# The edge pass of a graph transformer: nine quads of gathered rows, and another order of queries, feed-forward products, first product and carried maxima

## The chip, the cores and the metric

The kernel runs as one program on one core of a Trainium2 chip. The metric is the device time of one execution in microseconds (us), median over runs. The engines of the core work side by side, each through its own list of instructions: PE (TensorE, matrix products), DVE (VectorE), ACT (ScalarE), POOL (GpSimd, here the issuer of gathers) and SP (SyncE, here the issuer of plain DMAs). They wait for each other through semaphores.

## The reference, cut to what matters

Two layers of a graph network run over 3,125 nodes of 256 features and 100,000 edges sorted by target; all in f32. The change lies in the second layer's attention over edges and, mixed into the same stage for cover, the first half of a feed-forward block of the linear-attention branch:

```python
ep = ef @ We + be
scores = jnp.einsum('ehd,ehd->eh', q[dst], k[src] + ep[:, None, :]) * scale
scores = scores * ew[:, None]
m = jax.ops.segment_max(scores, dst, num_segments=n)
ex = jnp.exp(scores - m[dst])
s = jax.ops.segment_sum(ex, dst, num_segments=n)
out = jax.ops.segment_sum((ex / s[dst])[:, :, None] * v[src], dst, num_segments=n)
...
ff = jax.nn.relu(x @ W1 + b1) @ W2 + b2
```

## The kernel before

`stage_flash` is the edge pass. The edges lie in 832 chunks of 128; 16 chunks are a **window** (`NW` = 52 windows), 4 chunks a **quad** (`G` = 4 quads a window). A row that is gathered for an edge holds the key (256) and, per head, the value and a one (264), 520 numbers in all.

POOL gathers the rows of a chunk by the source number, one indirect DMA a chunk, into a ring of 32 chunk places (8 quads, two windows) in `sh.store`. Before it gathers a quad it waits (`hold`) until PE has summed the quad that lay in the place 8 quads earlier.

All engines run through `windows`, which calls `body(s, a, ffn)`: `s` is the window whose **s**cores are made, `a` the window before it, whose scores are already there and which is now **a**ggregated, and `ffn` half of one of 25 tiles of the feed-forward block. The order inside a body is written out by hand on each engine:

- For `s`, quad by quad: ACT makes a 0/1 matrix (`place`), PE brings the queries of the target nodes to the edges with it (`ask`, 12 products, into the one PSUM buffer `query`), DVE adds the edge features to the gathered keys (`add`), multiplies with the queries (`mult`) and sums per head (`reduce`); at the window's end `scale` makes `scaled`. A query buffer is free again when its `mult` is done. PE needs the numbers of the tiles for its addresses: `tile_numbers` loads them into registers (line 2965), 8 at a time.
- For `a`: PE transposes `scaled` (3122); DVE scans it for running maxima of each node within a chunk row (`within`, 3330 to 3334, result `z`); PE collects the chunk rows' ends (`ends`, 3138); DVE scans across them (`across`, 3340 to 3347, the last writes `fall`); PE spreads the carried maxima (`carried`, 3144 and 3145); DVE raises the maxima by them (`lower`, 3352 and 3357); PE turns scores minus maxima back (`pt`, 3157 to 3159); ACT takes the exponential (3246); DVE rescales the node sums (`rescale`, 3365) and weighs the values (`weigh`, 3370); ACT makes membership matrices (`belong`), PE sums the values by node (`collect`, 3107, and `fold`, 3114), and ACT stores the sums (`keep`, 3221).
- For `ffn`: PE makes 16 products `up` (3131), ACT rectifies them (3236), PE makes 8 products `down` (3151), and every second body DVE adds the result to a row of `work` (3411), at the end of the body.

The order on PE at the start of a body is: transposition, `up`, tile numbers, `ends`, `ask(s, 0)`, `carried`, `down`, `pt`, `ask(s, 1)`, tile numbers, `collect` and so on. On DVE: `add(s, 0)`, `within`, `across`, `add(s, 1)`, `lower`, `mult(s, 0)`, `rescale`, `weigh` twice, `mult(s, 1)` and so on. On ACT: `place`, rectify, `belong(a, 0)`, `diag` (a scaled 8x8 identity that `pt` needs), exponential.

`sh.work` (25 tiles of 256) is stored away to `work_d` before the pass, in five parts; its first 14 tiles then hold three rows in work, the second weight, the hidden rows and the input rows; 11 tiles lie idle. At the pass's end SP calls all of it back in one DMA, then `xn`, once the last window but one is summed.

Of the kernel before, what the change touches and what calls it, by code (L numbers as in the profile page):

```python
# [1823 lines left out]
def stage_ffg(nc, sh):  # L1824
# [3 lines left out]
    with ExitStack() as ctx:  # L1828
# [33 lines left out]
        with nc.Block() as block:  # L1862
# [81 lines left out]
            def _(dve):  # L1944
# [34 lines left out]
                dve.wait_ge(sh.work_back, 16)  # L1979
# [882 lines left out]
def stage_flash(nc, sh, w1, w2, b1, bo, alpha):  # L2862
# [6 lines left out]
    with ExitStack() as ctx:  # L2869
# [12 lines left out]
        spare = sh.work[:, :, :].rearrange("p t f -> p (t f)")  # L2882
        W2_AT, HIDDEN_AT, XT_AT, END = 3 * D, 3 * D + 2 * FB * D, 3 * D + 2 * FB * D + FB * P, 3 * D + 2 * FB * D + FB * P + KB * P
        used = sum(a * D < END for a, e in BACK)
        work = spare[:, 0:3 * D].rearrange("p (q f) -> p q f", q=3)
# [39 lines left out]
        gathered = sh.met  # L2925
# [35 lines left out]
        work_stored = [sem(f"work_stored{q}") for q in range(3)]  # L2961

# [19 lines left out]
        with nc.Block() as block:  # L2982
            @block.sync
            def _(sp):
# [60 lines left out]
                sp.dma_start(sh.work[:, :, :], sh.work_d).then_inc(sh.work_back, 16)  # L3045
                sp.wait_ge(sums_done, 2 * WI + WI * (NW - 1))
                sp.dma_start(sh.xn[:, :, :], sh.xn2_d).then_inc(sh.xn_back, 16)

            @block.gpsimd
            def _(pool):  # L3050
# [3 lines left out]
                def gather(w, p):  # L3054
                    for g in range(G):
                        hold(pool, sums_done, WI * w + (2 * g + 2), pool_ticks)
                        for k in range(4):
                            s = p * WS + 4 * g + k
                            c = WS * w + 4 * g + k
                            pool.indirect_dma_start(ring[:, s, :], None, sh.kv_d,  # L3060
                                                    bass.IndirectOffsetOnAxis(ap=sh.src_of[:, c:c + 1], axis=0)
                                                    ).then_inc(gathered[p][g], 16)

                for i in range(0, NW // 2):
                    for p in range(2):
                        gather(2 * i + p, p)
# [10 lines left out]
            def _(pe):  # L3077
# [20 lines left out]
                def collect(a, n):  # L3098

                    g = n // 2  # L3100
                    pe.wait_ge(member_ready, G * a.at + (g + 1))
                    pe.wait_ge(pv_ready, G * a.at + (g + 1))
                    if n < 2:
                        pe.wait_ge(added, WI * a.at + (n + 1))
                    for k in range(SUBS):
                        c = n % 2 * SUBS + k
                        pe.matmul(sums[:, n % 3, 0:W], member[:, g % 2, c, :], ring[:, a.side * WS + 4 * g + c, HI_],  # L3107
                                  start=(k == 0), stop=False)
# [8 lines left out]

                def body(s, a, ffn):
                    if a is not None:
                        pe.wait_ge(scaled_ready, a.at + 1)  # L3120
                        pe.wait_ge(exp_ready, a.at + 1)
                        pe.transpose(st, scaled[:, :], sh.ident[:, :]).then_inc(st_ready, 1)
                    if ffn is not None:
# [4 lines left out]
                        for m in range(FB):  # L3128
                            for k in range(KB):
                                c = (half * FB + m) * P  # L3130
                                last = pe.matmul(up[:, m * P:(m + 1) * P], w1_s[:, k, c:c + P], xt_s[:, k, :],
                                                 start=(k == 0), stop=(k == KB - 1))
                        last.then_inc(up_ready, 1)
                    if s is not None:
                        ask_tiles = tile_numbers(pe, s)
# [4 lines left out]
                    if s is not None:  # L3140
                        ask(s, 0, ask_tiles)
                    if a is not None:
# [3 lines left out]
                                  start=False, stop=True).then_inc(carry_ready, 1)  # L3146
                    if ffn is not None:
# [6 lines left out]
                    if a is not None:  # L3154
                        pe.wait_ge(p_ready, a.at + 1)
                        pe.wait_ge(diag_ready, a.at + 1)
                        pe.matmul(pt[:, 0:P], sh.ident[:, :], scaled[:, :], start=True, stop=False)
                        pe.matmul(pt[:, 0:P], top, minus[:, :], start=False, stop=True)
                        pe.matmul(pt[:, P:P + H], steps[:, a.side, 4 * WS:4 * WS + P], diag[:, :], start=True, stop=True
                                  ).then_inc(back_ready, 1)  # L3160
                    if s is not None:
                        ask(s, 1, ask_tiles)
# [28 lines left out]
            def _(act):  # L3191
# [32 lines left out]
                def body(s, a, ffn):  # L3224
# [3 lines left out]
                    if s is not None:  # L3228
                        place(s, 1)
                    if ffn is not None:  # L3230
# [8 lines left out]
                    if a is not None:  # L3239
                        belong(a, 0)  # L3240
                        tiles = tile_numbers(act, a)
                        act.wait_ge(chain_ready, a.at + 1)
                        act.activation(diag[:, :], sh.ident[0:H, 0:H], ACT.Copy, scale=fall[:, 0:1]).then_inc(diag_ready, 1)
                        act.activation(run[:, 0:1], run[:, WS:WS + 1], ACT.Copy)
# [25 lines left out]
            def _(dve):  # L3270
# [22 lines left out]
                def key_rows(s, g):  # L3293
                    return ring[:, s.side * WS + 4 * g:s.side * WS + 4 * g + 4, LO]

                def add(s, g):
                    dve.wait_ge(gathered[s.side][g], 64 * s.turn)
# [668 lines left out]
```

## Time and profile before

| what | value |
|---|---|
| median of 3 runs | 3592.3 us (3589.28 to 3593.52) |
| the profiled execution's own time | 3588.76 us |
| its span | 3587.0 us |
| busy in the span | PE 82%, PEld 62%, DVE 58%, ACT 48%, POOL 55% |
| granted TensorE clock, mean | 0.892 |

PE is the row of matrix products, PEld that of weight loads, which overlap them. A line such as L3107 is a line of the kernel. In a timeline a row has the start, the duration, the engine, the line, the operation, what is written from what, how many instructions were merged, and in brackets how long the engine stood idle before it and who ended that. Buffers are named by the tile they lie in: the ring shows as `store`, `hidden` and the feed-forward's inputs as `work`.

### The profile page before, as it was taken

Reading aid. Unit: us, or ns where it says so; the run is one execution under the profiler, and the core shown is the slowest. Engines: PE = TensorE matmul, PEld = TensorE weight load, DVE = VectorE, ACT = ScalarE, POOL = GpSimd, SP = SyncE. Lnnn points to the kernel's source line nnn. Section 1 sums busy time; section 2 is a strip of 40 time slices with the busy share of each in tenths; the row PEclk is TensorE's granted clock in tenths of the full one; section 3 lists DMA queues with packets and bytes.
Section 4 is the critical chain, followed back from the end, with each engine's and each line's share of the span. In section 5 each row is a group of like instructions: output and inputs, shape, how many; then the busy total and the mean of one; then the engine's idle time right before and its main releaser. Section 6 shows DMA issues by size and latency. Waiting matters only on the chain. (4 is left out here: it accounts for less than half of the span.)

```text
span 3587.0 us, 53395 instructions
## 1 busy us (share of the span) xinstructions
PE 2944.4 (82%) x13712; PEld 2216.5 (62%) x13712; DVE 2074.2 (58%) x4446; ACT 1735.2 (48%) x4098; POOL 1963.3 (55%) x1876
## 2 busy tenths in 40 slices
PE   2777768777777689959848999999999999889898
PEld 2455545555554578736436777777777777656565
DVE  6343333333333610056658989999999999843515
ACT  2444333333334222224336767777777777652423
POOL 3777777777774345402016777777777777530010
PEclk8788786878878689979869999999999999989899
DMA  6555555555552157642047888888888888610001
GB/s 162 146 149 147 143 149 146 153 148 141 148 140 63 37 187 217 199 171 78 12 151 225 230 234 235 233 230 237 235 235 235 230 241 231 201 68 0 27 0 36
DMA packets 362145, 560.74 MB, mean 156 GB/s; under 512 B 173242, under 2 KB 231571, under 8 KB 361445
## 3 DMA queue, kind: packets, MB, share of 16 engines
q0 software_dynamic: 113216, 348.74, 34.0%
q1 hardware_dynamic: 240774, 196.75, 18.5%
q10 hardware_dynamic: 7887, 12.11, 1.0%
q8 instruction: 116, 1.90, 0.2%
q14 instruction: 152, 1.25, 0.1%
HBM read 500.11 MB, written 58.48 MB: 156 GB/s over the span
## 5 line engine op out<-in xcount | busy, mean ns | idle before, releaser
L3060 POOL DMA_INDIRECT store<-kv_d,src_of x832 | 906.5, 1089 | 332.3 <-issue 248.2
L860 POOL DMA_INDIRECT agg_rows<-xn_d,src_of x832 | 793.0, 953 | 268.3 <-issue 243.1
L1033 PE MATMUL agg_sums<-agg_rows,agg_member 128*128 128x257 f32 x1664 | 570.4, 488 | 279.0 <-issue 140.3
L873 ACT ACTIVATE agg_rows<-agg_rows,weight_of 128x256 f32<-128x256 f32 x832 | 374.7, 500 | 614.2 <-DMA agg_rows<-xn_d,src_of 613.4
L1033 PEld LDWEIGHTS agg_sums<-agg_rows,agg_member 128*128 128x128 f32 x1664 | 367.4, 241 | 437.3 <-issue 190.2
L924 DVE TENSOR_TENSOR acc<-acc,agg_sums 128x257 f32 x416 | 176.4, 424 | 585.6 <-PE agg_sums L1033 570.8
L3107 PE MATMUL flash_sums<-store,flash_member 128*128 128x264 f32 x1664 | 427.6, 390 | 31.0 <-DVE store L3370 23.6
L3107 PEld LDWEIGHTS flash_sums<-store,flash_member 128*128 128x128 f32 x1664 | 313.4, 191 | 95.3 <-issue 44.0
L3301 DVE TENSOR_TENSOR store<-store,flash_ep 128x1024 f32<-128x1024 f32 x208 | 253.9, 1221 | 45.6 <-DMA store<-kv_d,src_of 29.8
L3114 PE MATMUL flash_sums<-acc,ident 128*128 x832 | 269.5, 406 | 1.8 <-ACT acc L3221 1.6
L3212 ACT ACTIVATE flash_member<-lane,lane_of 128x128 f32<-128x128 f32 x832 | 264.1, 395 | 0.0
L3370 DVE TENSOR_TENSOR store<-store,flash_pa 128x1056 f32<-128x1056 f32 x208 | 261.1, 1277 | 0.0
L3221 ACT ACTIVATE acc<-flash_sums 128x264 f32 x416 | 158.3, 380 | 206.6 <-PE flash_sums L3114 206.5
L3308 DVE TENSOR_TENSOR store<-store,flash_query 128x1024 f32<-128x1024 f32 x208 | 252.5, 1214 | 3.1 <-PE flash_query L3095 3.1
L3093 PE MATMUL flash_query<-q,flash_mem_t 128*128 x832 | 230.4, 277 | 26.1 <-DVE store L3308 13.6
L3312 DVE TENSOR_REDUCE flash_dots<-store 128x32 f32<-128x1024 f32 x208 | 247.9, 1212 | 1.8
L3094 PE MATMUL flash_query<-q,flash_mem_t 128*128 x832 | 230.5, 277 | 0.0
L3095 PE MATMUL flash_query<-early,flash_mem_t 128*128 x832 | 230.4, 277 | 0.0
L915 DVE TENSOR_SCALAR agg_member<-lane,lane_of 128x128 f32<-128x128 f32 x832 | 178.7, 303 | 9.5 <-issue 0.6
L3114 PEld LDWEIGHTS flash_sums<-acc,ident 128*128 128x128 f32 x832 | 137.6, 190 | 59.0 <-issue 47.3
L1817 DVE TENSOR_TENSOR moe_y<-moe_down,moe_b 128x512 f32<-128x512 f32 x32 | 22.1, 692 | 244.0 <-PE moe_down L1655 244.0
L3203 ACT ACTIVATE flash_mem_t<-flash_goal,minus_row 128x512 bf16<-128x512 bf16 x208 | 148.0, 712 | 20.3 <-PE flash_query L3095 13.7
(493 smaller groups left out, 5039.3 us busy)
## 6 DMA issues: line engine op xcount, KB each, us to landing
moe_w<-in_L_ffn_W_dram SPq DMA_DIRECT2D x64, 512.0 KB
agg_feats<-in_ef_t_dram SPq DMA_DIRECT2D x208, 128.0 KB
flash_goal<-goal_d SPq DMA_DIRECT2D x52, 512.0 KB, 5.4
agg_rows<-xn_d,src_of POOLq DMA_INDIRECT x832, 2.8
ep_d<-agg_ep SPq DMA_DIRECT2D x52, 256.0 KB
store<-kv_d,src_of POOLq DMA_INDIRECT x832, 5.1
flash_ep<-ep_d SPq DMA_DIRECT2D x416, 32.0 KB
flash_flags<-flags_d SPq DMA_DIRECT2D x416, 32.0 KB
```

The source lines that it names most:

```text
L860: pool.indirect_dma_start(rows[:, q, 0:D], None, sh.xn_d, bass.IndirectOffsetOnAxis(ap=sh.src_of[:, c:c + 1], axis=0)).then_inc(gathered[u ...
L873: act.activation(rows[:, q, 0:D], rows[:, q, 0:D], ACT.Copy, scale=sh.weight_of[:, bass.ds((UI * i + u) * SUBS + k, 1)]).then_inc(weighted, 1)
L1033: last = pe.matmul(sums[:, j % 4, 0:W], member[:, c % (2 * BI * SUBS), :], rows[:, c % NB, :], start=(c % SUBS == 0), stop=(c % SUBS == SU ...
L3060: pool.indirect_dma_start(ring[:, s, :], None, sh.kv_d, bass.IndirectOffsetOnAxis(ap=sh.src_of[:, c:c + 1], axis=0)).then_inc(gathered[p][ ...
L3094: pe.matmul(to, hot, sh.q_parts[:, bass.ds(t, 1), D:2 * D], start=False, stop=False)
L3107: pe.matmul(sums[:, n % 3, 0:W], member[:, g % 2, c, :], ring[:, a.side * WS + 4 * g + c, HI_], start=(k == 0), stop=False)
L3114: pe.matmul(sums[:, n % 3, 0:W], sh.ident[:, :], sh.acc[:, bass.ds(tiles[n], 1), :, :].rearrange("p a h v -> p (a h v)"), start=False, sto ...
L3212: act.activation(member[:, g % 2, k, :], sh.lane[:, :], ACT.Abs, scale=-1.0, bias=sh.lane_of[:, bass.ds(WS * a.at + (4 * g + k), 1)])
L3301: dve.tensor_tensor(r, r, ep[:, s.side, 4 * g:4 * g + 4, :].unsqueeze(2).to_broadcast([P, 4, H, DH]), ALU.add).then_inc(add_done, 1)
L3308: dve.tensor_tensor(r, r, query[:, :].rearrange("p (k f) -> p k f", k=4), ALU.mult).then_inc(mult_done, 1)
L3312: dve.tensor_reduce(dots[:, g * 4 * H:(g + 1) * 4 * H].rearrange("p (k h) -> p k h", h=H), key_rows(s, g).rearrange("p k (h d) -> p k h d" ...
L3370: dve.tensor_tensor(r, r, e.unsqueeze(3).to_broadcast([P, 4, H, VW]), ALU.mult).then_inc(pv_ready, 1)
```

## The change

- The ring gets a ninth quad place: the idle tiles of `sh.work` from tile 14 on. Quads go round all nine places in turn (`quad`), each with a semaphore of its own, and POOL's `hold` waits for the quad 9 back. Before the first use of the ninth place POOL waits for the five stores of `work`.
- SP calls `work` back in two parts: 14 tiles where all of it was called, the other 11 behind `xn` when the last window is summed. The reader in a later stage waits for both.
- On PE the tile numbers and `ask(s, 0)` go in front of `up`; `up` is split, 8 products before `ends` and 8 after; `ask(s, 1)` and `pt` go in front of `down`.
- On DVE `mult(s, 0)` and `add(s, 1)` change places around `lower`.
- On ACT rectifying goes behind `belong(a, 0)`, the tile numbers and `diag`.

```diff
@@ -1976,7 +1976,7 @@
-                dve.wait_ge(sh.work_back, 16)
+                dve.wait_ge(sh.work_back, 32)
                 for g, tiles in GROUPS:
@@ -2880,8 +2880,12 @@
         spare = sh.work[:, :, :].rearrange("p t f -> p (t f)")
+        RING = 2 * G + 1
         W2_AT, HIDDEN_AT, XT_AT, END = 3 * D, 3 * D + 2 * FB * D, 3 * D + 2 * FB * D + FB * P, 3 * D + 2 * FB * D + FB * P + KB * P
+        QUAD_AT = -(-END // D) * D
         used = sum(a * D < END for a, e in BACK)
+        places = [ring[:, 4 * q:4 * q + 4, :] for q in (4, 0, 1, 2, 3, 5, 6, 7)]
+        places.append(spare[:, QUAD_AT:QUAD_AT + 4 * KV].rearrange("p (k c) -> p k c", c=KV))
         work = spare[:, 0:3 * D].rearrange("p (q f) -> p q f", q=3)
@@ -2960,6 +2964,9 @@
+        def quad(w, g):
+            return places[(G * w.at + g) % RING]
+
         def tile_numbers(eng, w):
@@ -3042,28 +3049,31 @@
                     sp.wait_ge(work_stored[q], 16 * len(range(q, NT, 3)))
-                sp.dma_start(sh.work[:, :, :], sh.work_d).then_inc(sh.work_back, 16)
+                sp.dma_start(sh.work[:, 0:QUAD_AT // D, :], sh.work_d[:, 0:QUAD_AT // D, :]).then_inc(sh.work_back, 16)
                 sp.wait_ge(sums_done, 2 * WI + WI * (NW - 1))
                 sp.dma_start(sh.xn[:, :, :], sh.xn2_d).then_inc(sh.xn_back, 16)
+                sp.wait_ge(sums_done, 2 * WI + WI * NW)
+                sp.dma_start(sh.work[:, QUAD_AT // D:NT, :], sh.work_d[:, QUAD_AT // D:NT, :]).then_inc(sh.work_back, 16)
...
-                def gather(w, p):
-                    for g in range(G):
-                        hold(pool, sums_done, WI * w + (2 * g + 2), pool_ticks)
-                        for k in range(4):
-                            s = p * WS + 4 * g + k
-                            c = WS * w + 4 * g + k
-                            pool.indirect_dma_start(ring[:, s, :], None, sh.kv_d,
-                                                    bass.IndirectOffsetOnAxis(ap=sh.src_of[:, c:c + 1], axis=0)
-                                                    ).then_inc(gathered[p][g], 16)
-
-                for i in range(0, NW // 2):
-                    for p in range(2):
-                        gather(2 * i + p, p)
+                def gather(n):
+                    if n >= RING:
+                        hold(pool, sums_done, 2 * WI + 2 * (n - RING) + 2, pool_ticks)
+                    if n == RING - 1:
+                        for part in sh.work_out:
+                            pool.wait_ge(part, 16)
+                    for k in range(4):
+                        c = 4 * n + k
+                        pool.indirect_dma_start(places[n % RING][:, k, :], None, sh.kv_d,
+                                                bass.IndirectOffsetOnAxis(ap=sh.src_of[:, c:c + 1], axis=0)
+                                                ).then_inc(gathered[n % RING], 16)
+
+                for n in range(G * NW):
+                    gather(n)
                 pool.wait_ge(sh.bias_in, 32)
@@ -3104,7 +3114,7 @@
                         c = n % 2 * SUBS + k
-                        pe.matmul(sums[:, n % 3, 0:W], member[:, g % 2, c, :], ring[:, a.side * WS + 4 * g + c, HI_],
+                        pe.matmul(sums[:, n % 3, 0:W], member[:, g % 2, c, :], quad(a, g)[:, c, HI_],
                                   start=(k == 0), stop=False)
@@ -3115,35 +3125,48 @@
+                def raise_rows(half, some):
+                    for m in some:
+                        for k in range(KB):
+                            c = (half * FB + m) * P
+                            last = pe.matmul(up[:, m * P:(m + 1) * P], w1_s[:, k, c:c + P], xt_s[:, k, :],
+                                             start=(k == 0), stop=(k == KB - 1))
+                    return last
+
                 def body(s, a, ffn):
...
                         pe.transpose(st, scaled[:, :], sh.ident[:, :]).then_inc(st_ready, 1)
+                    if s is not None:
+                        ask_tiles = tile_numbers(pe, s)
+                        ask(s, 0, ask_tiles)
                     if ffn is not None:
...
                         pe.wait_ge(hidden_ready, 2 * i + (half + 1))
-                        for m in range(FB):
-                            for k in range(KB):
-                                c = (half * FB + m) * P
-                                last = pe.matmul(up[:, m * P:(m + 1) * P], w1_s[:, k, c:c + P], xt_s[:, k, :],
-                                                 start=(k == 0), stop=(k == KB - 1))
-                        last.then_inc(up_ready, 1)
-                    if s is not None:
-                        ask_tiles = tile_numbers(pe, s)
+                        raise_rows(half, range(0, FB // 2))
                     if a is not None:
...
                                   ).then_inc(ends_ready, 1)
-                    if s is not None:
-                        ask(s, 0, ask_tiles)
+                    if ffn is not None:
+                        raise_rows(half, range(FB // 2, FB)).then_inc(up_ready, 1)
                     if a is not None:
...
                                   start=False, stop=True).then_inc(carry_ready, 1)
+                    if s is not None:
+                        ask(s, 1, ask_tiles)
+                    if a is not None:
+                        pe.wait_ge(p_ready, a.at + 1)
+                        pe.wait_ge(diag_ready, a.at + 1)
+                        pe.matmul(pt[:, 0:P], sh.ident[:, :], scaled[:, :], start=True, stop=False)
+                        pe.matmul(pt[:, 0:P], top, minus[:, :], start=False, stop=True)
+                        pe.matmul(pt[:, P:P + H], steps[:, a.side, 4 * WS:4 * WS + P], diag[:, :], start=True, stop=True
+                                  ).then_inc(back_ready, 1)
                     if ffn is not None:
@@ -3151,15 +3174,6 @@
                         last.then_inc(down_ready, 1)
-                    if a is not None:
-                        pe.wait_ge(p_ready, a.at + 1)
-                        pe.wait_ge(diag_ready, a.at + 1)
-                        pe.matmul(pt[:, 0:P], sh.ident[:, :], scaled[:, :], start=True, stop=False)
-                        pe.matmul(pt[:, 0:P], top, minus[:, :], start=False, stop=True)
-                        pe.matmul(pt[:, P:P + H], steps[:, a.side, 4 * WS:4 * WS + P], diag[:, :], start=True, stop=True
-                                  ).then_inc(back_ready, 1)
-                    if s is not None:
-                        ask(s, 1, ask_tiles)
                     if a is not None:
@@ -3227,6 +3241,12 @@
                         place(s, 1)
+                    if a is not None:
+                        belong(a, 0)
+                        tiles = tile_numbers(act, a)
+                        act.wait_ge(chain_ready, a.at + 1)
+                        act.activation(diag[:, :], sh.ident[0:H, 0:H], ACT.Copy, scale=fall[:, 0:1]).then_inc(diag_ready, 1)
+                        act.activation(run[:, 0:1], run[:, WS:WS + 1], ACT.Copy)
                     if ffn is not None:
@@ -3237,11 +3257,6 @@
                     if a is not None:
-                        belong(a, 0)
-                        tiles = tile_numbers(act, a)
-                        act.wait_ge(chain_ready, a.at + 1)
-                        act.activation(diag[:, :], sh.ident[0:H, 0:H], ACT.Copy, scale=fall[:, 0:1]).then_inc(diag_ready, 1)
-                        act.activation(run[:, 0:1], run[:, WS:WS + 1], ACT.Copy)
                         act.wait_ge(back_ready, a.at + 1)
@@ -3291,10 +3306,10 @@
                 def key_rows(s, g):
-                    return ring[:, s.side * WS + 4 * g:s.side * WS + 4 * g + 4, LO]
+                    return quad(s, g)[:, :, LO]
...
                 def add(s, g):
-                    dve.wait_ge(gathered[s.side][g], 64 * s.turn)
+                    dve.wait_ge(gathered[(G * s.at + g) % RING], 64 * ((G * s.at + g) // RING + 1))
                     if g == 0:
@@ -3376,11 +3391,11 @@
                     if s is not None:
-                        add(s, 1)
+                        mult(s, 0)
                     if a is not None:
...
                     if s is not None:
-                        mult(s, 0)
+                        add(s, 1)
                     if a is not None:
```

## Rows read from the trace of the kernel before

**Rows 1.** Busy time by stretch: stretch, length, PE, PEld, DVE, ACT, POOL, granted clock, DMA share, GB/s:

```profile
2000.00:3000.00 1000.00, 949.70 (x5613) 763.48 (x5614) 918.92 (x1250) 724.13 (x1816) 738.31 (x676) 1.00 0.81 234
3100.00:3200.00 100.00, 74.06 (x334) 54.78 (x333) 64.20 (x163) 58.51 (x153) 20.52 (x8) 0.86 0.32 118
```

**Rows 2.** Line 3320, stretch 1880 to 3110: count, durations in ns, first and last start:

```profile
L3320 DVE SCALAR_TENSOR_TENSOR flash_scaled<-flash_dots,weight_of x51: 372/374/378, 1901.0 to 3087.5; 128x128 f32<-128x128 f32 x51
```

**Rows 3.** Timeline of one window, and the starts of the next two:

```profile
2402.59 0.33 PE L3122 MATMUL flash_small<-ident,flash_scaled 128*128 128x128 f32 x1
...
2402.75 1.96 PE L3131 MATMUL flash_up<-work,store 128*128 128x128 f32 x16
...
2404.51 0.19 DVE L3334 TENSOR_TENSOR flash_z<-flash_own,flash_ahead_top 128x32 f32<-128x32 f32 x1
...
2404.75 0.23 PE L3138 MATMUL flash_small<-flash_z,flash_row_head 128*8 128x32 f32 x2
...
2404.96 0.28 PE L3093 MATMUL flash_query<-q,flash_mem_t 128*128 x1
2405.02 0.23 DVE L3340 TENSOR_TENSOR_SCAN flash_run<-flash_steps,flash_run,flash_small 8x16 f32<-8x16 f32 x1 [0.32 <-PE flash_small L3138]
...
2405.59 0.20 DVE L3347 TENSOR_SCALAR flash_fall<-flash_run,flash_back 8x1 f32<-8x1 f32 x1
...
2406.27 1.23 DVE L3301 TENSOR_TENSOR store<-store,flash_ep 128x1024 f32<-128x1024 f32 x1 [0.49 <-DMA store<-kv_d,src_of]
2406.31 0.31 PE L3144 MATMUL flash_small<-flash_bar,ident 128*128 128x32 f32 x2
...
2406.88 1.99 PE L3151 MATMUL flash_down<-work 128*128 128x256 f32 x8
...
2407.67 0.78 DVE L3357 SCALAR_TENSOR_TENSOR flash_ahead_top<-flash_flags,flash_sides,flash_ahead_top 128x128 f32<-128x128 f32 x2
...
2408.36 1.21 DVE L3308 TENSOR_TENSOR store<-store,flash_query 128x1024 f32<-128x1024 f32 x1
...
2408.71 0.38 PE L3157 MATMUL flash_small<-flash_scaled,ident 128*128 128x128 f32 x2
...
2409.67 0.28 ACT L3246 ACTIVATE flash_pa<-flash_small 128x136 f32<-128x136 f32 x1 [1.55 <-PE flash_small L3159]
2409.82 0.28 PE L3093 MATMUL flash_query<-q,flash_mem_t 128*128 x1 [0.19 <-DVE store L3308]
...
2410.09 0.43 DVE L3365 TENSOR_TENSOR acc<-acc,flash_pa 128x264 f32 x1 [0.52 <-ACT flash_pa L3246]
...
2410.45 2.42 DVE L3370 TENSOR_TENSOR store<-store,flash_pa 128x1056 f32<-128x1056 f32 x2
...
2425.98 0.33 PE L3122 MATMUL flash_small<-ident,flash_scaled 128*128 128x128 f32 x1 [0.23 <-DVE flash_scaled L3320]
...
2449.70 0.33 PE L3122 MATMUL flash_small<-ident,flash_scaled 128*128 128x128 f32 x1 [0.24 <-DVE flash_scaled L3320]
```

**Rows 4.** Who waited for whom, DVE, stretch 1960 to 3050: us, times, longest:

```profile
DVE store L3301 <- DMA store<-kv_d,src_of: 22.3, 38, 2.4
```

**Rows 5.** PE's sequencer in that window, by line: ns, first and last start:

```profile
L3127 PEldq EVENT_SEMAPHORE  x1: 51/51/51, 2402.6 to 2402.6; - x1
...
L2965 PEldq TENSOR_LOAD <-tile_id x1: 597/597/597, 2402.8 to 2402.8; - x1
```

**Rows 6.** Groups of instructions, POOL, stretch 1960 to 3050: busy, mean ns, idle before:

```profile
L3060 POOL DMA_INDIRECT store<-kv_d,src_of x736 | 805.8, 1095 | 286.5 <-issue 218.6 <-PE flash_sums L3114 67.9
```

**Rows 7.** Timeline of the end of the pass:

```profile
3091.58 0.32 SPq L3045 DMA_DIRECT2D work<-work_d  x1
...
3105.70 1.23 DVE L3301 TENSOR_TENSOR store<-store,flash_ep 128x1024 f32<-128x1024 f32 x1 [5.32 <-DMA store<-kv_d,src_of]
...
3141.41 0.71 PE L3114 MATMUL flash_sums<-acc,ident 128*128 x2
...
3148.85 2.08 PE L3501 MATMUL ao_prod<-ao_wo,ao_at 128*128 128x256 f32 x4
```

**Rows 8.** DMA issues, stretch 3080 to 3180: size, us from issue to landing:

```profile
work<-work_d SPq DMA_DIRECT2D x1, 3200.0 KB, 13.9
```

More of the change, by code:

```diff
@@ L2924, in stage_flash @@
         weights_in = sem("weights_in")
-        gathered = sh.met
+        gathered = sh.met[0] + sh.met[1] + [sh.met_spare]
         goal_in = [sem(f"goal_in{p}") for p in range(2)]
@@ L3367, in weigh @@
                 def weigh(a, g):
-                    r = ring[:, a.side * WS + 4 * g:a.side * WS + 4 * g + 4, HI_].rearrange("p k (h v) -> p k h v", h=H)
+                    r = quad(a, g)[:, :, HI_].rearrange("p k (h v) -> p k h v", h=H)
                     e = pa[:, 0:P].rearrange("p (h j) -> p j h", h=H)[:, 4 * g:4 * g + 4, :]
@@ L3811, in build @@
         sh.met = [[ctx.enter_context(nc.semaphore(f"met{p}{g}")) for g in range(WS // 4)] for p in range(2)]
+        sh.met_spare = ctx.enter_context(nc.semaphore("met8"))
         sh.x_in = ctx.enter_context(nc.semaphore("x_in"))
```

## The prediction, made before the result was known

> **What bounds the kernel now.** I read the page's slices first: the edge pass is the stretch from about 1,860 to 3,145 us. The view of busy time by stretch [rows 1] shows its steady part: between 2,000 and 3,000 us PE is busy 949.7 of 1,000 us and DVE 918.9, at granted clock 1.00. Two engines are nearly full, so what counts is who waits for whom inside one window. The line of the scaled scores [rows 2] gives the rhythm: 50 periods lie between its first start there, 1901.0, and its 51st and last, 3087.5, so 1186.5 / 50 = 23.73 us each.
>
> Then I walked one window in the timeline [rows 3]. Take as t = 0 the transposition of the scores, 2402.59. DVE turns them into running maxima and has `z` at 2404.51 + 0.19 = t 2.11. PE's `ends` follows at t 2.16. DVE's `across` starts at t 2.43 and ends with `fall` at 2405.59 + 0.20, t 3.20. `add(s, 1)` should come next; it starts at t 3.68, 0.49 late, and the row names the gather. That is the wait which the ninth quad aims at. In the stretch 1960 to 3050 it makes 22.3 us in 38 of 46 windows [rows 4]. But look at what comes behind: `lower` ends near t 5.86 (2407.67 + 0.78), while PE is in the `down` products until about 2406.88 + 1.99, t 6.28, and `pt` starts at t 6.12, the moment their pipeline lets it. `pt` waited for PE, not for DVE. From `pt` it is 0.96 to the exponential (2409.67) and 0.42 more to `rescale` (2410.09, t 7.50), before which DVE stands 0.52 although `mult(s, 0)` had ended at t 6.98. So the usual 0.49 for the gather is covered by PE; without it DVE would stand longer before `rescale`. After `rescale` DVE has one instruction at the back of the other until the next scores: the next transposition is at 2425.98, 15.89 later. Thus a window is (time of `rescale`, 7.50) + 15.89 = 23.39. The next one, whose start holds the `down` addition on DVE, is 2449.70 - 2425.98 = 23.72. Their mean is 23.555; the remaining 23.73 - 23.555 = 0.175 I put down to windows in which the gather is so late that PE doesn't cover it.
>
> So the question for each edit is: what does it do to the time of `rescale`, counted from the transposition?
>
> **The order on PE before `ends`.** Before, 16 `up` products stand between transposition and `ends`, and `z` ends last by 0.05 us. After, in front of `ends` come: the tile numbers' load, `ask(s, 0)`, and 8 `up` products.
> - The load is one PE sequencer instruction, `TENSOR_LOAD`, 0.597 us in this window, started at 2402.8 [rows 5]: 0.2 after the transposition starts, behind which it stands in program order. Now it is hidden under 1.96 us of queued `up` products. After the change only the 0.33 of the transposition is queued ahead of it. It ends between t 0.61 (if it starts with the transposition) and t 0.81 (if it starts where it does now). From a satisfied wait to the first `ask` product it is 0.21 (`ends` 2404.75 to 2404.96). First product of `ask(s, 0)`: t 0.82 to 1.02. I take 0.90.
> - `ask(s, 0)` takes 1.35 (2404.96 to `carried`, 2406.31).
> - 8 of 16 `up` products: the 16 take 1.96 with the last one's own 0.28, so (1.96 - 0.28) / 15 = 0.112 apart, 8 are 0.90.
> `ends` then starts at t 0.90 + 1.35 + 0.90 = 3.15, not 2.16. `z` (t 2.11, or some 0.3 later with the `down` addition in front) no longer matters, so both kinds of windows become alike.
>
> **From `ends` to `rescale`.** Before: 5.34 (t 2.16 to 7.50). After: `across` begins 0.27 behind `ends` and lasts 0.77; then `mult(s, 0)`, whose query rows were ready at t 2.3, 0.08 for the drain and 1.21; PE's `ask(s, 1)` begins 0.25 after the multiplication ends (2409.57 to 2409.82), because the query buffer is one, and takes 1.35; only behind it stands `pt`: 0.96 to the exponential and 0.42 to `rescale`. Sum 0.27 + 0.77 + 0.08 + 1.21 + 0.25 + 1.35 + 0.96 + 0.42 = 5.31. So moving `down` (1.99) off this chain gains nothing: `ask(s, 1)` and its wait for the multiplication have its place. `carried` and the other 8 `up` products run under `across` and the multiplication; `lower` and `add(s, 1)` (0.98 + 1.22 after the multiplication) end about 0.9 before `rescale`, so the gather's wait, moved some 2.7 us later and given a quad of lead, is gone, and what is late next is the exponential. `rescale` at t 3.15 + 5.31 = 8.46.
>
> **Behind `rescale`.** The order on DVE is untouched: 15.89. `down`, now between `pt` and `collect`, starts near t 7.9 and ends by 9.9; `collect` waits for the first `weigh`, 0.36 + 1.21 after `rescale`, t 10.0: covered, and if it weren't, 0.1 to 0.2. The rectified hidden rows on ACT come behind `diag`, ready near t 6, two before `down` wants them. Period: 8.46 + 15.89 = 24.35, against 23.73: +0.62. For 50 periods +31.0 us. Its bounds: `ends` at t 3.34 (load as late as now, `ask` 0.07 slower from a cold queue) gives +0.81, +40; the load wholly hidden gives `ends` at t 0.16 + 0.21 + 1.35 + 0.90 = 2.62, period 23.82, +0.09, +4.5.
>
> **Gathers and ends of the pass.** POOL's 736 gathers cost 1.095 + 0.39 us each, of which 67.9 / 736 = 0.09 is waiting for a free place [rows 6]; 16 of them need at most 16 x 1.39 = 22.3 us without that, less than 24.35, so with nine quads it runs ahead. The last window of additions now stands 5.32 us for rows [rows 7], behind the 3,200 KB of `work` that are called back at 3091.58. With a quad of lead these gathers are issued some 5 us sooner and 14 / 25 of the reload is in their way: -5.3, or 0 if they still queue. The second part of the reload, 11 / 25 of a transfer that takes 13.9 us, is some 6.1 us [rows 8] from the last fold's end on (3141.41 + 0.71); the output weights are called behind it, and PE uses them at 3148.85: +1, bounds 0 and +6. The wait for all five stores of `work` stands before POOL's 33rd gather, 32 x 1.39 = 44 us into the pass, and the stores were issued before the pass: 0, and no gain can come of it. Sum: +31.0 - 5.3 + 1.0 = +26.7 on the profiled 3588.76, 3615.5. That execution was 3.5 below the median of the three runs, 3592.3; the same step on the median is **3619.0 us**, +0.74%.
>
> **A rule that would change the sum.** In the trace the wait and load instructions behind a waiting transposition begin with it, not sooner: the `EVENT_SEMAPHORE` of line 3127, whose conditions are old by then, starts at 2402.6 and the load at 2402.8, both after the scores, which PE had stood for [rows 3, 5]. The Trainium skill (Advanced Engine Details and Errata, Sequencer Loop) says that an engine instruction is pushed into the engine's queue to wait there for its semaphores, and that others can be read meanwhile. By that rule the load would run while the transposition still waits, the case "hidden" above: +4.5 instead of +31. These rows speak against it for this engine.
>
> **Rivals.**
> - *Load hidden* (0.16): +4.5, and -5.3 + 1 at the end: about 3592, no difference, between 3586 and 3597. For it: now, too, the load runs while products that stand before it are still to come (2402.8 to 2403.4, `up` until 2404.71); against it: that it begins only with the transposition [rows 5]. The rule of the Trainium skill above would bring it about.
> - *The gather's wait was the bound* (0.12), the case on the other side: if `rescale` follows `add(s, 1)` and not PE, taking 22.3 / 46 = 0.485 a window away gives -24.2, with the end -5.3: 3563. It decides if `ends` comes no later than now and `pt` no later than DVE is done. For it: 38 waits of 46; against it: the 0.52 before `rescale`, with DVE idle and PE in `down`.
> - *The lead is not enough* (0.06): the DMA engines, busy 0.81, bring the quads as late as before. The window is then still 24.35, as the addition has 2.7 us more, but the 5.32 at the end stays: 3624.
> - *Clock* (0.04): PE stands longer at two places a window. At the clock of the stretch 3100 to 3200, 0.86 [rows 1], PE's 0.95 x 23.73 = 22.5 us of work would need 26.2 and bind: +2.4 a window, above 3700. Against it: 1.00 over the whole 1,000 us.
> - *Forecast* (0.62): 3607 to 3633, from 0.4 (the load starts with the transposition, and 0.1 more is saved in the queue) to 0.8 a window, with the bounds of the end.
>
> **Range and chances.** 3588 to 3634 holds the forecast, the missing lead and most of the hidden load, about 0.81. A difference under 0.2% (7.2 us) can't be told from none here. Slower: 0.62 + 0.06 + 0.04 = 0.72; same 0.12 and faster 0.04 of the hidden load; faster by the gathers 0.12, so 0.16 in all.
>
> **What would show it.** After: `ends` 3.0 to 3.4 us behind the transposition (2.16 now), with PE idle some 0.5 behind the transposition; no wait of the additions for rows; the wait of `across` for `ends` about 1.2 a window and that of `rescale` for the exponential about 0.9; PE idle about 0.8 between `carried` and `ask(s, 1)`; a rhythm of 24.35. I'd be wrong if the load started before the scores were there, if the waiting moved to a third place behind `rescale` (then the 15.89 is the failing term), or if the granted clock fell.

## The result, and the profile after

The changed kernel takes 3630.5 us (median of 4 runs, 3629.97 to 3634.29), the kernel before 3592.5 on the same chip (4 runs): the ratio is 1.0110, with a 95% interval from 1.0097 to 1.0124. That is 38 us slower, where 26.7 had been forecast. The profiled execution took 3630.6; its span grew by 41.8, from 3587.0 to 3628.8, more than the medians, since the profiled execution of the kernel before lies 3.5 below its median. Of all the executions told of here one lies far off, one of the four of kernel 5 below, at 6511 us: why isn't known, the median given for that kernel counts it (the other three have 3557.4) and its ratio leaves it out.

First the view of busy time by stretch of the changed kernel (columns as in [rows 1]):

```profile
2000.00:3000.00 1000.00, 924.90 (x5427) 740.78 (x5426) 888.45 (x1207) 699.46 (x1753) 732.10 (x654) 1.00 0.79 226
...
3130.00:3140.00 10.00, 6.11 (x36) 4.63 (x36) 6.95 (x16) 4.95 (x15) 6.25 (x6) 0.77 0.86 265
3140.00:3150.00 10.00, 9.40 (x37) 7.66 (x38) 7.72 (x8) 6.20 (x13) 0.00 (x0) 0.72 0.24 95
```

The clock is 1.00 as before, but PE and DVE have both lost work in 1,000 us, 25 and 30 us of it [rows 1]: in the same time they get through fewer windows. No engine became the bound; both wait more. The line of the scaled scores, now 3335, gives the rhythm of the same 50 periods:

```profile
L3335 DVE SCALAR_TENSOR_TENSOR flash_scaled<-flash_dots,weight_of x51: 372/373/377, 1901.4 to 3129.2; 128x128 f32<-128x128 f32 x51
```

It is (3129.2 - 1901.4) / 50 = 24.56 us where it was 23.73 [rows 2], and over the 50 periods (1227.8 against 1186.5) that makes 41.3 us: nearly all of the 41.8 by which the span grew. Then the timeline of one window:

```profile
2418.63 0.33 PE L3140 MATMUL flash_small<-ident,flash_scaled 128*128 128x128 f32 x1 [0.24 <-DVE flash_scaled L3335]
2419.48 0.28 PE L3103 MATMUL flash_query<-q,flash_mem_t 128*128 x1 [0.52 <-issue]
...
2420.55 0.19 DVE L3349 TENSOR_TENSOR flash_z<-flash_own,flash_ahead_top 128x32 f32<-128x32 f32 x1
...
2420.83 1.06 PE L3132 MATMUL flash_up<-work,store 128*128 128x128 f32 x8
2421.81 0.23 PE L3152 MATMUL flash_small<-flash_z,flash_row_head 128*8 128x32 f32 x2
...
2422.08 0.23 DVE L3355 TENSOR_TENSOR_SCAN flash_run<-flash_steps,flash_run,flash_small 8x16 f32<-8x16 f32 x1 [1.34 <-PE flash_small L3152]
...
2422.64 0.20 DVE L3362 TENSOR_SCALAR flash_fall<-flash_run,flash_back 8x1 f32<-8x1 f32 x1
2423.02 1.22 DVE L3323 TENSOR_TENSOR store<-store,flash_query 128x1024 f32<-128x1024 f32 x1 [0.18 <-issue]
...
2424.50 0.28 PE L3103 MATMUL flash_query<-q,flash_mem_t 128*128 x1 [0.83 <-DVE store L3323]
...
2425.12 1.22 DVE L3316 TENSOR_TENSOR work<-work,flash_ep 128x1024 f32<-128x1024 f32 x1
...
2425.84 0.39 PE L3166 MATMUL flash_small<-flash_scaled,ident 128*128 128x128 f32 x2
...
2426.80 0.28 ACT L3261 ACTIVATE flash_pa<-flash_small 128x136 f32<-128x136 f32 x1 [2.50 <-PE flash_small L3168]
...
2427.23 0.43 DVE L3380 TENSOR_TENSOR acc<-acc,flash_pa 128x264 f32 x1 [0.89 <-ACT flash_pa L3261]
```

Counted from the transposition (2418.63), `ask(s, 0)` begins at t 0.85, `ends` at t 3.18, while `z` had been there at t 2.11; `across` stands 1.34 for `ends`. `ask(s, 1)` begins at t 5.87, 0.26 after the multiplication has ended, `pt` follows it at t 7.21 and `rescale` at t 8.60. The addition at 2425.12 doesn't wait for rows at all. One line of PE's sequencer in this window tells why `ask(s, 0)` is late:

```profile
L2972 PEldq TENSOR_LOAD <-tile_id x1: 589/589/589, 2418.6 to 2418.6; - x1
```

The load of the tile numbers starts with the transposition, as assumed, in each of the steady windows 5 to 8 ns ahead of it. It ends at t 0.58, and 0.27 later the first product starts. The view of waits, stretch 1960 to 3050 (us, times, longest), puts sizes to it:

```profile
DVE flash_run L3355 <- PE flash_small L3152: 52.7, 44, 1.5
DVE acc L3380 <- ACT flash_pa L3261: 40.6, 45, 1.0
...
PE flash_query L3103 <- DVE store L3323: 32.7, 39, 0.9
...
PE flash_query L3103 <- issue: 23.2, 44, 0.6
```

The first two of these waits in the kernel before, in the same view:

```profile
DVE acc L3365 <- ACT flash_pa L3246: 28.6, 45, 0.9
...
DVE flash_run L3340 <- PE flash_small L3138: 14.7, 46, 0.3
```

DVE's wait for gathered rows (22.3 us in [rows 4]) is gone. In its place DVE stands 1.2 a window for `ends`, 0.3 before, and 0.9 for the exponential, 0.6 before. At the pass's end no addition waits for rows any more (5.32 in [rows 7]).

### The profile page after: what moved, and what is told of

Same layout as the page of the kernel before. It is cut to its first block and busy times, and to the rows that moved or that the text cites. A ratio compares the mean times of both kernels' runs of the same rounds, so it can differ in the third digit from the quotient of the medians.

```text
span 3628.8 us, 53389 instructions
## 1 busy us (share of the span) xinstructions
PE 2972.3 (82%) x13712; PEld 2236.0 (62%) x13712; DVE 2068.8 (57%) x4446; ACT 1734.7 (48%) x4098; POOL 1988.1 (55%) x1876
## 5 line engine op out<-in xcount | busy, mean ns | idle before, releaser
L3071 POOL DMA_INDIRECT store<-kv_d,src_of x740 | 827.9, 1119 | 304.3 <-issue 213.8
L3117 PE MATMUL flash_sums<-store,flash_member 128*128 128x264 f32 x1480 | 381.4, 391 | 14.9 <-issue 14.9
L3117 PEld LDWEIGHTS flash_sums<-store,flash_member 128*128 128x128 f32 x1480 | 279.5, 191 | 77.3 <-issue 31.5
L3316 DVE TENSOR_TENSOR store<-store,flash_ep 128x1024 f32<-128x1024 f32 x185 | 225.7, 1220 | 13.2 <-DMA flash_ep<-ep_d 13.2
L3323 DVE TENSOR_TENSOR store<-store,flash_query 128x1024 f32<-128x1024 f32 x185 | 225.1, 1217 | 11.3 <-issue 8.4
L3385 DVE TENSOR_TENSOR store<-store,flash_pa 128x1056 f32<-128x1056 f32 x185 | 231.0, 1267 | 0.0
L3327 DVE TENSOR_REDUCE flash_dots<-store 128x32 f32<-128x1024 f32 x185 | 221.3, 1215 | 1.6
L1023 PEld LDWEIGHTS agg_edge<-agg_we,agg_feats 128*128 128x128 f32 x832 | 142.8, 244 | 30.9 <-issue 11.0
```

The costliest lines, as they stand in the source:

```text
L3071: pool.indirect_dma_start(places[n % RING][:, k, :], None, sh.kv_d, bass.IndirectOffsetOnAxis(ap=sh.src_of[:, c:c + 1], axis=0)).then_inc( ...
L3117: pe.matmul(sums[:, n % 3, 0:W], member[:, g % 2, c, :], quad(a, g)[:, c, HI_], start=(k == 0), stop=False)
L3316: dve.tensor_tensor(r, r, ep[:, s.side, 4 * g:4 * g + 4, :].unsqueeze(2).to_broadcast([P, 4, H, DH]), ALU.add).then_inc(add_done, 1)
L3385: dve.tensor_tensor(r, r, e.unsqueeze(3).to_broadcast([P, 4, H, VW]), ALU.mult).then_inc(pv_ready, 1)
```

## The experiments

My theory: a window takes (time of `rescale` after the transposition) + 15.89, so only what stands on PE ahead of `ends` and ahead of `pt` counts. The rivals: the ring of nine quads costs something; the order of DVE does; PE's total work binds. Beside kernels 1, 2, 3 and 5 the kernel before took 3589.8 us, beside the others 3589.0; the ratios stand against these. Products are counted as the profile lists them: one f32 product of the program is two there, so that `range(0, FB // 2)` is four `down` products. This table, worked out from the timelines, shows means over the same 40 steady windows, us after the transposition; it is what the experiments are read by.

| kernel | time | `ends` | `pt` | `rescale` | from there to the next transposition | period |
|---|---|---|---|---|---|---|
| before | 3592.5 | 2.34 | 6.43 | 7.83 | 15.89 | 23.72 |
| changed | 3630.5 | 3.20 | 7.24 | 8.63 | 15.89 | 24.52 |
| 1 nine quads alone | 3580.0 | 2.32 | 6.30 | 7.68 | 15.89 | 23.57 |
| 2 order alone | 3629.4 | 3.20 | 7.24 | 8.63 | 15.89 | 24.52 |
| 3 load early | 3597.4 | 2.56 | 6.60 | 7.99 | 15.89 | 23.88 |
| 4 `pt` first | 3678.8 | 3.19 | 6.63 | 8.12 | 17.47 | 25.59 |
| 5 `down` split, nine quads | 3558.9 | 2.33 | 5.72 | 7.20 | 15.89 | 23.09 |
| 6 changed, mended | 3570.6 | 2.56 | 6.08 | 7.49 | 15.89 | 23.38 |
| 7 `down` split, eight quads | 3582.2 | 2.39 | 6.12 | 7.61 | 15.90 | 23.51 |

The changed period is 0.80 longer, and the loss lies ahead of `ends`: there it is 0.86 more, while from `ends` to `rescale` it is 0.06 less (5.43, before 5.49).

**1. Nine quads alone.** The kernel before with the ninth quad (ring, its waits, the reload in two parts), all orders as before:

```diff
+        RING = 2 * G + 1
+        def quad(w, g):
+            return places[(G * w.at + g) % RING]
...
+                for n in range(G * NW):
+                    gather(n)
```

> The kernel before with nine quad places alone, all orders as before. Chain theory (the time of rescale is set by PE's order, the gather's wait is covered but for 0.175 us a window): rhythm 23.56 us, 3592.5 - 8.7 - up to 5.3 at the end = 3579 to 3584. If the wait for rows was the bound: 3563. If the ninth place itself costs the time of the whole change: near 3630.

It took 3580.0 us, ratio 0.9966 (0.9954 to 0.9979). The ring is a gain by itself. In stretch 1960 to 3050 DVE's waits are now these two:

```profile
DVE acc L3375 <- ACT flash_pa L3256: 41.1, 46, 0.9
DVE flash_run L3350 <- PE flash_small L3148: 14.6, 46, 0.3
```

The wait for rows, 0.49 a window in [rows 4], has not become 0.49 of gain: the wait for the exponential has grown to 41.1 us in 46 windows, from 28.6 in 45 in the kernel before, some 0.27 a window: that part was covered by `down` on PE, as the prediction had said. The period fell by 0.15, about the 0.175 that it had put down to late gathers. And not all of the 0.49 was a wait for rows: in all 46 windows the addition still starts 0.12 behind `fall` though its rows are there:

```profile
2423.18 0.20 DVE L3357 TENSOR_SCALAR flash_fall<-flash_run,flash_back 8x1 f32<-8x1 f32 x1
2423.50 1.23 DVE L3311 TENSOR_TENSOR store<-store,flash_ep 128x1024 f32<-128x1024 f32 x1
```

**2. Order alone.** The changed kernel's orders on PE, ACT and DVE, with eight quads and one reload:

```diff
+                        ask_tiles = tile_numbers(pe, s)
+                        ask(s, 0, ask_tiles)
...
-                        add(s, 1)
+                        mult(s, 0)
                     if a is not None:
                         lower(a)
                     if s is not None:
-                        mult(s, 0)
+                        add(s, 1)
```

> The orders of the changed kernel with eight quad places as before. Chain theory: rhythm 24.5 us as in the changed kernel, because add(s, 1) now comes 2.7 us later and the rows are there without the ninth place; 3630, up to 3636 with the wait at the end of the pass. If the ninth place costs the time: near 3592.

3629.4 us, ratio 1.0099 (1.0082 to 1.0116): window for window the changed kernel. The order costs it all, and it alone already removes the wait for rows, of which one is left in the stretch 1960 to 3050:

```profile
DVE store L3306 <- DMA store<-kv_d,src_of: 0.2, 1, 0.2
```

So in the changed kernel the ninth quad has nothing left to do inside the windows: with the old order it is worth 9.7 us, with the new one nothing that the times show; only the last period is shorter (27.5 us, against 30.2 in this kernel, where the additions of the last window still stand 6.3 for rows).

**3. Load early.** The changed kernel with the load ahead of the transposition's waits, so that it runs under the last products of the window before:

```diff
                 def body(s, a, ffn):
+                    if s is not None:
+                        ask_tiles = tile_numbers(pe, s)
                     if a is not None:
                         pe.wait_ge(scaled_ready, a.at + 1)
...
-                        ask_tiles = tile_numbers(pe, s)
                         ask(s, 0, ask_tiles)
```

> The changed kernel with the load of the tile numbers for ask(s, 0) in front of the transposition's wait. Chain theory: the first product of ask(s, 0) comes at 0.37 instead of 0.85 us behind the transposition, ends 0.48 sooner, rhythm 24.49 - 0.48 = 24.01, 3630 - 24 = 3606. If the load's 0.59 us don't lie on the chain (the window is full elsewhere): 3630.

3597.4 us, ratio 1.0021 (1.0010 to 1.0032): 33 of the 38 us are back, more than I expected. The timeline shows why:

```profile
2407.01 0.32 PE L3142 MATMUL flash_small<-ident,flash_scaled 128*128 128x128 f32 x1
2407.24 0.28 PE L3103 MATMUL flash_query<-q,flash_mem_t 128*128 x1
```

`ask(s, 0)` comes 0.23 behind the transposition here (median 0.20), 0.65 sooner than at t 0.85. I had put the 0.21 from a satisfied wait to the first product behind the 0.16 after which the next product follows the transposition in [rows 3]; once the load is gone, the sequencer's wait for that product begins 0.02 behind the start of the transposition, and both pieces run side by side. Of the 0.86 that `ends` had lost, 0.64 was the load; the other 0.22 stays.

**4. `pt` first.** The changed kernel with `pt` ahead of `ask(s, 1)`:

```diff
-                    if s is not None:
-                        ask(s, 1, ask_tiles)
                     if a is not None:
                         pe.wait_ge(p_ready, a.at + 1)
...
+                    if s is not None:
+                        ask(s, 1, ask_tiles)
```

> The changed kernel with one thing moved: the products `pt` stand before `ask(s, 1)` on PE, not behind it. If the place of `ask(s, 1)` in the chain were all that costs, `pt` would begin when `lower` has ended, near t 6.6 instead of 7.22, `rescale` at t 7.95 instead of 8.60, the rhythm 23.85 and the time about 3598. The rival says that PE's own queue then binds: `ask(s, 1)` from t 7.4 to 8.8, all eight `down` products behind it until 10.8, while `collect` is wanted at t 9.65; DVE would stand behind `rescale` for about 1.1 us, the rhythm would be 24.75 and the time about 3643.

3678.8 us, ratio 1.0243 (1.0226 to 1.0260): slower than either theory said. `pt` did begin where `lower` ends (6.63) and `rescale` came 0.51 sooner, but the part behind grew to 17.47. Two windows that follow one another tell how; first the timeline of PE:

```profile
2401.82 0.49 PE L3164 MATMUL flash_small<-flash_scaled,ident 128*128 128x128 f32 x2 [1.59 <-DVE flash_ahead_top L3372]
...
2426.56 0.49 PE L3164 MATMUL flash_small<-flash_scaled,ident 128*128 128x128 f32 x2 [1.59 <-DVE flash_ahead_top L3372]
...
2428.08 0.27 PE L3105 MATMUL flash_query<-early,flash_mem_t 128*128 x1
2428.19 0.34 PE L3103 MATMUL flash_query<-q,flash_mem_t 128*128 x1
...
2428.53 0.42 PE L3105 MATMUL flash_query<-early,flash_mem_t 128*128 x1
2428.74 0.42 PE L3103 MATMUL flash_query<-q,flash_mem_t 128*128 x1
```

and busy time by stretch, `ask(s, 1)` and `down` in the first and in the second window:

```profile
2403.00:2407.30 4.30, 4.30 (x27) 3.79 (x25) 3.99 (x5) 2.05 (x6) 2.42 (x2) 1.00 0.77 200
2428.00:2432.30 4.30, 4.30 (x19) 3.48 (x17) 4.25 (x5) 1.79 (x5) 2.16 (x2) 0.60 0.87 236
```

In both windows PE stands 1.59 ahead of `pt`; behind it PE is busy without a gap (4.30 of 4.30), and further on DVE stands for the queries that PE brings late, a wait that the changed kernel doesn't have (stretch 1960 to 3050):

```profile
DVE store L3323 <- PE flash_query L3105: 55.1, 37, 2.4
```

So PE's queue binds, as the rival said. In the first the clock stays at 1.00; such windows take 24.77 us, the 24.75 of the rival. In the second the clock granted over 4.3 us is 0.60 on the mean: from 2428.2 on the same products run 0.21 apart and no longer 0.11, at the lower of the two levels, 1.2 GHz. Those windows take 26.42. Nearly all the way through the two kinds alternate, and half of 1.65 us times 50 is 41, near the 36 by which the time lies above the rival's 3643.

**5. `down` split, with nine quads.** Kernel 1 with four `down` products ahead of `pt` and four behind, nothing else moved (`lower_rows` issues the products that it is given):

```diff
                         pe.wait_ge(down_added, i + 1)
-                        for m in range(FB):
...
-                        last.then_inc(down_ready, 1)
+                        lower_rows(half, range(0, FB // 2))
...
+                    if ffn is not None:
+                        lower_rows(half, range(FB // 2, FB)).then_inc(down_ready, 1)
```

> The kernel before with nine quad places and with down split: four products before pt, four behind it. Chain theory: add(s, 1) starts at 3.3, lower ends at 5.4, pt starts there and not at 6.1 behind all of down, rescale comes at 6.85 instead of 7.50 (7.82 with the down addition); PE still brings ask(s, 1) by 8.5, when the first weighed values are ready. Rhythm 22.9 to 23.2, 3550 to 3567. If the window is bound by the sum of PE's or DVE's work: 3580, as nine places alone.

3558.9 us, ratio 0.9904 (0.9884 to 0.9925), faster than both kernels. `pt` now waits for DVE and not for PE, in the view of waits 24.4 us in 47 windows:

```profile
PEld flash_small L3170 <- DVE flash_ahead_top L3372: 24.4, 47, 0.8
```

Kernel 1 has no such line. `pt` comes 0.58 sooner than in kernel 1 and `rescale` 0.48: this confirms the reading in [rows 3] that `pt` had waited for `down`, and that the prediction's chain through `pt` sets the window.

**6. Changed, mended.** Kernel 3 with `pt` ahead of `ask(s, 1)` and `down` split around both, so that PE's stand ahead of `pt` is filled:

```diff
+                        lower_rows(half, range(0, FB // 2))
...
+                        ask(s, 1, ask_tiles)
+                        lower_rows(half, range(FB // 2, FB)).then_inc(down_ready, 1)
```

> The changed kernel with three things moved on PE: the load of the tile numbers ahead of the transposition's waits, `pt` ahead of `ask(s, 1)`, and `down` in two halves, four products ahead of `pt` and four behind `ask(s, 1)`. If the chain of the prediction is right, `pt` begins when `lower` has ended, t 5.97, `rescale` at t 7.36, the rhythm is 23.25 and the time about 3567: the changed order itself is no loss once these two waits are out of it. If the order of DVE (`mult(s, 0)` ahead of `lower`) is what costs, `rescale` stays near t 7.96 and the time near 3597.

3570.6 us, ratio 0.9939 (0.9921 to 0.9957). The DVE order of the change is kept, and the kernel is 60 us faster than the changed one; from `ends` to `rescale` it takes 4.93, against 4.87 in kernel 5, which has the old DVE order and the same split. So that order costs next to nothing. But kernel 5 is 12 us faster, as its `ends` comes 0.23 sooner (2.33 against 2.56): what is left of the new order on PE ahead of `ends` is still a loss, and no run shows a gain from the new orders. `rescale` comes at 7.49, 0.13 later than expected. Here the clock stays at 1.00 from 2,000 to 3,000 us. Where kernel 4 stood 1.59 ahead of `pt`, PE now stands 0.70 a window for ACT's rectified rows and then works at `down` (stretch 1960 to 3050):

```profile
PE flash_down L3138 <- ACT work L3262: 32.3, 46, 0.9
```

That the shorter stand is what keeps the clock up wasn't tried.

**7. `down` split, with eight quads.** The edit of 5 made to the kernel before:

```diff
+                        lower_rows(half, range(0, FB // 2))
...
+                        lower_rows(half, range(FB // 2, FB)).then_inc(down_ready, 1)
```

> The kernel before, eight quads, with `down` in two halves, four products ahead of `pt` and four behind. If PE's `down` products had covered the wait for the gather, taking them out of `pt`'s way without the ninth quad uncovers it: about 0.4 a window slower than the same edit with nine quads, 3575 to 3585 (and the wait at `add(s, 1)` is in the trace as long as before or longer). If the ninth quad is worth the same with and without cover, 3569.

3582.2 us (10 runs, 3574.5 to 3592.0), ratio 0.9978 (0.9966 to 0.9989). The wait for rows is as long as in [rows 4], but in its place it now counts:

```profile
DVE store L3306 <- DMA store<-kv_d,src_of: 23.8, 42, 1.9
```

The ninth quad is worth 23 us with the split (3582.2 to 3558.9, on two chips on which the kernel before took 3589.0 and 3589.8) and 10 without it, since `down` no longer covers part of the wait.

## Why the prediction was right, and where it was short

- **The chain.** The model "`rescale` + 15.89" was right in the strictest way that could be tested: the second term is 15.89 or 15.90 in eight of nine kernels, and the periods differ only by the time of `rescale`. The exception is kernel 4, where PE's queue and clock bind.
- **The load** was exposed where forecast: first product of `ask(s, 0)` at t 0.85 (forecast 0.90, bounds 0.82 to 1.02), `ends` at t 3.18 in the window shown and 3.20 on the mean (3.15). Kernel 3 shows its price by taking it away. The rule of the Trainium skill (Advanced Engine Details and Errata, Sequencer Loop), that an engine instruction is pushed into a queue and waits there, would have let it run ahead, if the reading goes on meanwhile; for this load the trace disagrees, since it starts 6 ns before the transposition and not before the scores. The 0.07 that the upper bound adds to `ask` for a cold queue shows in no run: `ask(s, 0)` took 1.35 behind the stand of 0.52 as well.
- **From `ends` to `rescale`** I had 5.31; it is 5.43. The mis-sized step is the 0.08 "for the drain" ahead of `mult(s, 0)`: DVE stands 0.19 there, in all 44 windows of the stretch 1960 to 3050. That is 0.11 x 50 = 5.5 us. The prediction had no row for it. The trace shows two pieces: the drain ends 0.03 behind `fall` in every kernel; `add`, which waits for one semaphore, starts 0.12 behind `fall` (kernels 1 and 5), and `mult`, which waits for two, has an instruction of its own for one of them (line 3321), which starts at 0.12 too, and `mult` starts 0.07 behind that.
- **Period.** Rescale at 8.63 and not 8.46, so 24.52 and not 24.35. That is 8.5 us over 50 periods; a first one of 26.4 makes the mean 24.56, so +41.3 where +31.0 was forecast. These 10.3 are most of the 15.1 us by which the sum fell short of the two spans (41.8, not 26.7). A tenth of a microsecond taken lightly comes back 50 times. And there was some luck in the range: +41.3 for the windows is beyond the +40 that was their bound, and 41.8 on the earlier median of 3592.3 would have been 3634.1, just over the 3634; the profiled execution before, 3.5 below its median, made the difference of the medians smaller.
- **End of the pass.** The 5.32 wait is gone as forecast, and yet the last period fell only from 29.8 to 27.5, -2.3 and not -5.3. Two rows of the timeline show what came in its place:

```profile
3138.90 0.43 DVE L3380 TENSOR_TENSOR acc<-acc,flash_pa 128x264 f32 x1 [2.18 <-ACT flash_pa L3261]
...
3149.64 1.22 DVE L3323 TENSOR_TENSOR work<-work,flash_query 128x1024 f32<-128x1024 f32 x1 [2.28 <-PE flash_query L3105]
```

  Both are waits behind PE, while the clock is 0.77 and 0.72 in the stretch 3130 to 3150 (rows above). The prediction had left the clock out of these windows, in which the feed-forward products have run out. It was low there in the kernel before, too (0.71 in the stretch 3091 to 3101), so a low clock is not new. That the clock alone makes the two waits was not tried. With the old orders the ninth quad took more off the last period: 29.8 to 26.3 (kernel 1) and, with the split, 30.2 to 25.5 (kernels 7 and 5).
- **Reload.** What follows the last scaled scores took 472.1 us, 469.7 before: +2.4 for a forecast of +1, within its bounds of 0 and +6.
- **Rivals.** "Load hidden" fell with the first row of PE's sequencer, and kernel 3 is that rival made real: a period of 23.82 was forecast for it and 23.88 measured (`ends` at 2.56 and not 2.62, and the 0.12 of above on the way to `rescale`), a time of 3592 forecast and 3597 measured; its last period, 27.5, is no shorter than the changed kernel's. "The gather's wait was the bound" fell too: taken away alone, the wait gave 9.7 us and not 24. "Lead not enough" fell with the missing wait. "Clock" didn't come about in the changed kernel (1.00), but was nearer than its 0.04 said: kernel 4 moved one group of products, and it fell in nearly every second window.

## What to carry to other kernels

Find the one instruction on the bound engine behind which everything runs back to back, write the period as the time of that instruction plus a constant, and price every edit by what it does to that time: here one such sum explained eight of nine kernels. A register load is an instruction in an engine's order like any other, so when work moves to the front of a loop body, look at which load of addresses moves with it, and issue that load ahead of the wait that opens the body. A wait that vanishes from the list of waits is no gain until the next one in line is known: the ninth quad was worth 10 us, 23 us or nothing, depending on what stood behind it.

## What the runs showed of the hardware

- A register load of 0.59 us that stands on PE behind a product whose weight load waits on a semaphore begins 5 to 8 ns ahead of that product, never sooner, although nothing it needs is late (44 of 44 windows of the changed kernel). Issued ahead of the wait (kernel 3), it runs under the last products of the window before, and the stretch from `rescale` to the transposition is no longer for it: 15.89 in both.
- The granted clock can fall within a window in which PE is busy most of the time: after one stand of 0.52 and one of 1.59 us, and only in nearly every second window, though the stands are alike in both (kernel 4: 0.60 over 4.3 us in the one, 1.00 in the other). What makes the one window differ from the other was not found.
- On DVE a large instruction behind a chain of small ones and a drain, its inputs long there, starts 0.12 us behind the chain's end when it waits for one semaphore (46 of 46 windows of kernel 1), and 0.19 when it waits for two, one of them in an instruction of its own (44 of 44 of the changed kernel). Between small instructions with a drain it was 0.07; why the large one takes 0.12 stays open.
